# Two quantisation scale rows spread by TensorE instead of through memory, and the load queue in another order

## The chip, the cores and the metric

One Trainium2 chip; the program runs on all 8 of its cores at once. Each core handles one of 8 batch rows (128 tokens of width 256) with the same weights, and there is no exchange between cores. The metric is the device time in microseconds of the slowest core.

## What is computed

The reference is a stack of two gated layers. Layer 0 is an attention with 32 query heads of width 8, followed by a feed-forward with quantised and dequantised weights; layer 1 is an attention through a latent of width 64 with 16 heads and a feed-forward with 4-bit weights. Cut to what the change touches:

```python
def _quant_dequant(v, axis):
    scale = jnp.maximum(jnp.max(jnp.abs(v), axis=axis, keepdims=True) / 127.0, 1e-08)
    return jnp.clip(jnp.round(v / scale), -127.0, 127.0) * scale
...
xq, w1q = _ste(x, axis=-1), _ste(w_gate_up, axis=-1)      # w_gate_up: 1408 x 256, one scale per row
gate_up = jnp.einsum('bsh,oh->bso', xq, w1q)
h = jax.nn.silu(gate_up[..., :704]) * gate_up[..., 704:]
hq, w2q = _ste(h, axis=-1), _ste(w_down, axis=-1)         # w_down: 256 x 704, one scale per row
return jnp.einsum('bsi,oi->bso', hq, w2q)
...
x = x + jnp.tanh(g_xattn[0]) * _L0_xattn_ref(_layernorm(x), ctx_512, ctx_512)
x = x + jnp.tanh(g_ffn[0]) * _L0_ffn_ref(_layernorm(x), ...)
x = x + jnp.tanh(g_xattn[1]) * _L1_xattn_ref(_layernorm(x), ctx_512, ...)
x = x + jnp.tanh(g_ffn[1]) * _L1_ffn_ref(_layernorm(x), ...)   # 4-bit weights: (q - 7.5) * scale, plus LoRA and biases
```

## The kernel before, in words

Everything of a core stays in SBUF. Tokens lie on the 128 partitions; the order on each engine is written out by hand, and semaphores join them. There are four stages in a row: attention 0, feed-forward 0, attention 1, feed-forward 1.

**Loads.** SyncE (SP) issues every load, in program order, on one queue; each transfer is spread over the core's 16 DMA engines. Up to the first piece of Wq (`load_wq(0)`) nothing is waited for. After it, before the change, come in this order: the way of the first scale row through memory with the second piece of Wq inside it, the start of the second scale row, a wait for the last transposed block of the first feed-forward's weights (`w1T_full`, 6), the codes of the last layer's up weights (`upq`, 1024 KB, into the place that the first feed-forward's weights leave free) and their scales (`ups`, four pieces of 256 KB, each row read by 64 partitions), then what attention 1 needs (`wq_s` pieces 2 and 3, `kcq_s` 0 to 3 of 384 KB, the rotary table, `wqrT_s`), then fifteen small loads of the last layer, of which `tb` is the last, and at the end the down weights (`dnq`, `dns`).

**The scale rows.** The weights are quantised with one scale per output row. Output rows of a weight lie on partitions (11 blocks of 128 for w1, 2 for w2), so the scales come out as columns `w1c[:, 1, :]` (128 x 11) and `w2c[:, 1, :]` (128 x 2). The results of the products have the output rows on the free axis, so the scales are needed as one long row, the same on all partitions: `w1s_b` (128 x 1408) and `w2s_b` (128 x 256). Before the change TensorE transposes the columns, ScalarE copies them out (`w1sT`, `w2sT`), a transfer writes them to device memory, and another reads that row back into all 128 partitions.

**Who waits.** VectorE multiplies by `w1s_b` at L727 and L729. ScalarE multiplies `w2s_b` by the gate at L524; behind it on ScalarE stand the copies `hqT` (L527), on which the down product of feed-forward 0 rests (`W2T`), and VectorE uses `w2s_b` at L741. VectorE turns the up codes into weights at L754 (`WU`), behind a wait for all five of `upq` and `ups` (`l_up`); behind it on VectorE stands the rotary step `rope(n)` (L769, L771) of attention 1. ScalarE casts the LoRA rows at L567 (`lu_part`) behind a wait for all small loads (`l_small`, one semaphore for the lot); VectorE goes on with L815, and behind that stands `rope(4)`.

**TensorE's order around the change.** Values of attention 0 (`values0`), its output transposes, then six rounds `gate_up_weights(r)` that transpose w1 (each followed by a copy on ScalarE, L472), `keys1(0)` of attention 1, the two transposes of the quantised input (`xqm`), and the products of feed-forward 0. In attention 1 the order is `queries1(0)`, `queries1(1)`, `big(0)`, `queries1(2)`, `big(1)`, `queries1(3)`, `big(2)`, where `big(n)` needs `kcq_s` and, from n = 2 on, the bank that `rope(n - 2)` has read.

Of the kernel before, what the change touches and what calls it, by code (L numbers as in the profile page):

```python
# [5 lines left out]
ACT = mybir.ActivationFunctionType  # L6
ALU = mybir.AluOpType
X = mybir.AxisListType.X
F32 = mybir.dt.float32
# [71 lines left out]
def stacked_ffn_attention_kernel(nc, x, ctx_kv, consts, shift_masks, g_xattn, g_ffn, w1, w2, wkr, wqr, wqr_t, wo_t, kckv, wq_t, kcq, rope_q,  # L81
                                 up_a, up_b, dn_a, dn_b, b_up, b_dn, upq_t, ups_t, dnq_t, dns_t, out):
    with ExitStack() as stack:
        def sb(name, shape, dt=F32):
            return stack.enter_context(nc.sbuf_tensor(name, shape, dt))
# [39 lines left out]
        w1sT, w2sT = sb("w1sT", [OC, P]), sb("w2sT", [2, P])  # L125
# [87 lines left out]
        w2_scaled, w2q_ready, w2sT_full = sem("w2_scaled"), sem("w2q_ready"), sem("w2sT_full")  # L213
        w1T_full, w1T_ready, w1s_full, w1sT_ready, w1s_ready = sem("w1T_full"), sem("w1T_ready"), sem("w1s_full"), sem("w1sT_ready"), sem("w1s_ready")
        w2T_full, w2T_ready, w2sT_ready, w2s_loaded, w2s_ready, spread_out = sem("w2T_full"), sem("w2T_ready"), sem("w2sT_ready"), sem("w2s_loaded"), sem("w2s_ready"), sem("spread_out")
# [54 lines left out]
        scale_rows = [nc.dram_tensor(n, (rows, P), F32, kind="Internal").ap() for n, rows in (("w1_scale_row", OC), ("w2_scale_row", 2))]  # L270
# [4 lines left out]
        def _(sp):  # L275
# [27 lines left out]

            sp.wait_ge(w1sT_ready, 1)
            load(scale_rows[0], w1sT[:], spread_out)
            load_wq(1)
            sp.wait_ge(spread_out, 16)
            load(w1s_b, scale_rows[0].rearrange("c p -> (c p)").partition_broadcast(P), w1s_ready)
            sp.wait_ge(w2sT_ready, 1)
            load(scale_rows[1], w2sT[:], spread_out)  # L310

            sp.wait_ge(w1T_full, WROUNDS)
            load(upq.rearrange("p (c h) -> p c h", c=DC), upq_t.rearrange("(c p) h -> p c h", p=P), l_up)
            sp.wait_ge(spread_out, 32)
            load(w2s_b[:], scale_rows[1].rearrange("c p -> (c p)").partition_broadcast(P), w2s_loaded)
            for b in range(D // BLK):
                load(WU[(b % 2) * BLK:(b % 2 + 1) * BLK, (b // 2) * FH:(b // 2 + 1) * FH], ups_t[b].partition_broadcast(BLK), l_up)
            load_wq(2)
            load_kcq(0)
            load(rope_s[0:HALF], rope_q, l_rope)  # L320
            load(wqrT_s[:], wqr_t, l_wqrT)
            load_kcq(1)
            load_wq(3)
            load_kcq(2)
# [10 lines left out]
            load(tb[:], b_dn.partition_broadcast(P), l_small)  # L335

# [90 lines left out]
        def _(act):  # L427
# [55 lines left out]
            act.wait_ge(w1s_full, 1)  # L483
            sc.copy(w1sT[:], bank[4][0:OC, 0:P]).then_inc(w1sT_ready, 1)
# [7 lines left out]
            act.wait_ge(w2sT_full, 1)  # L492
            sc.copy(w2sT[:], bank[4][0:2, P:2 * P]).then_inc(w2sT_ready, 1)
# [28 lines left out]
            act.wait_ge(w2s_loaded, 16)  # L522
            act.wait_ge(gates_ready, 2)
            sc.activation(w2s_b[:], w2s_b[:], ACT.Copy, scale=tf[:, 0:1]).then_inc(w2s_ready, 1)  # L524
# [75 lines left out]
        def _(dve):  # L600
# [123 lines left out]
            dve.wait_ge(w1s_ready, 16)  # L724
# [143 lines left out]
        def _(pe):  # L868
# [123 lines left out]
            pe.wait_ge(w1_scaled, 2)  # L992
            pe.wait_ge(n2_ready, 1)
            tr(bank[4][0:OC, 0:P], w1c[:, 1, :]).then_inc(w1s_full, 1)
# [22 lines left out]

            outputs0(0)
            outputs0(1)
            for r in range(WROUNDS):  # L1020
                gate_up_weights(r)
                if r in (1, 3):
                    pe.wait_ge(n2_ready, 2)
                    for h in (r + 7, r + 8):
                        fold_out(h)

            pe.wait_ge(w2_scaled, 1)
            pe.wait_ge(w1sT_ready, 1)
            tr(bank[4][0:2, P:2 * P], w2c[:, 1, :]).then_inc(w2sT_full, 1)
# [24 lines left out]
            pe.wait_ge(w2sT_ready, 1)  # L1054
# [306 lines left out]
```

## Time and profile before

| | |
|---|---|
| time, median of 3 runs | 105.91 us (104.03 to 107.91) |
| profiled execution: span of the slowest core (core 4) | 104.0 us |
| spans of the eight cores in it | 96.8 to 104.0 us |
| TensorE busy | 85.5 us (82%) |
| VectorE, ScalarE, GpSimd busy | 61.5, 44.3, 29.5 us |
| DMA | 15.99 MB, mean 154 GB/s |

The time of a run is that of its slowest core from the first to the last instruction, so the profiled execution's own time is its span, 104.0 us, at the low end of the three runs. Busy shares are averages over stages with different limits. What decides here is which wait ends last at each place, and for the transfers when each was issued and when it landed.

### The profile page before, as it was taken

To read this page: it belongs to the slowest core of one execution; us is meant where nothing else is said; L and a number is where in the kernel's file an instruction comes from. 1 tells how busy PE (TensorE), PEld (TensorE's weight loads), DVE (VectorE), ACT (ScalarE), POOL (GpSimd) and SP (SyncE) were. 2 spreads that over 40 slices of the span, in tenths; PEclk is the share of its full clock that TensorE was granted. 3 is DMA by queue.
4 is the path that set the end of the run, shared out by engine and by line. 5 is a ranking of instruction groups with operands and counts; after the bars stand their busy time and mean duration, and the time that the engine had idled before them with its cause. 6 is when DMAs were issued, how large, how long until landed. Compare 5 with 4: busy or idle time off the path is not lost.

```text
span 104.0 us, 1752 instructions; the slowest of 8 cores (96.8 to 104.0 us)
## 1 busy us (share of the span) xinstructions
PE 85.5 (82%) x637; PEld 61.2 (59%) x637; DVE 61.5 (59%) x152; ACT 44.3 (43%) x123; POOL 29.5 (28%) x56
## 2 busy tenths in 40 slices
PE   0891986999999998409989999685499999899990
PEld 0761662333176775103789888683485957589790
DVE  0369795549668498103399851099757599954011
ACT  4020441646585995029532220343672986003210
POOL 5784000008935000000065950324847000020000
PEclk9999679555699999965599999999957999999999
DMA  2499998994049489899999998998200000000001
GB/s 63 92 329 224 215 303 315 339 337 171 31 130 256 113 202 210 38 271 227 325 212 319 336 185 108 260 220 191 67 6 0 0 0 0 0 0 0 6 0 50
DMA packets 10574, 15.99 MB, mean 154 GB/s; under 512 B 2515, under 2 KB 7072, under 8 KB 10438
## 3 DMA queue, kind: packets, MB, share of 16 engines
q1 hardware_dynamic: 10566, 15.89, 59.9%
q8 instruction: 5, 0.08, 0.4%
q14 instruction: 3, 0.02, 0.1%
HBM read 15.75 MB, written 0.14 MB: 153 GB/s over the span
## 4 chain that ended last, share of the span: by engine, by line
PE 40%; SPq 25%; DMA 20%; ACT 5%; DVE 5%; issue 4%; DVEq 0%
SPq L277 25%; PE PB L870 22%; DMA kckv_s<-in_kckv 12%; PE PA L870 11%; DMA tb<-in_b_dn 7%; PE PA L873 6%; ACT arena L547 2%; DMA w_scale_row<-w2sT 1%; ACT lu_part L567 1%; DVE nm L790 1%; ACT W1T L472 1%; PE PB L873 1%; DVE arena L802 1%; DVE arena L769 1%; DVE mx L788 1%
## 5 line engine op out<-in xcount | busy, mean ns | idle before, releaser
L870 PE MATMUL PB<-arena,kcq_s 128*96 128x128 f32 x64 | 9.4, 295 | 2.7 <-ACT arena L537 2.7
L353 POOL TENSOR_TENSOR rv<-rv,neghalf 128x1 f32<-128x1 f32 x4 | 2.2, 556 | 33.1 <-DVE rv L615 33.1
L411 POOL TENSOR_TENSOR arena<-arena 96x512 f32<-96x512 f32 x7 | 8.8, 1262 | 7.1 <-DVE arena L771 7.1
L870 PEld LDWEIGHTS PB<-arena,kcq_s 128*96 128x96 f32 x64 | 8.1, 178 | 3.5 <-ACT arena L537 3.1
L870 PE MATMUL PB<-x 128*128 128x256 f32 x16 | 7.3, 604 | 2.9 <-DMA x<-in_x 2.9
L397 POOL TENSOR_SCALAR arena<-arena,w1c 128x256 f32<-128x256 f32 x11 | 5.0, 479 | 14.8 <-DVE w1c L638 14.8
L870 PE MATMUL PA<-xT,wq_s 128*128 128x128 f32 x64 | 8.6, 280 | 0.4 <-DVE xT L749 0.4
L870 PEld LDWEIGHTS PA<-xT,wq_s 128*128 128x128 f32 x64 | 7.7, 191 | 1.0 <-issue 0.9
L873 PE MATMUL PA<-cst,arena 128*128 128x128 f32 x48 | 7.5, 293 | 0.5 <-DVE arena L735 0.3
L873 PEld LDWEIGHTS PA<-cst,arena 128*128 128x128 f32 x48 | 5.6, 148 | 3.3 <-issue 1.2
L769 DVE TENSOR_TENSOR arena<-PB,rope_s 96x512 f32<-96x512 f32 x8 | 5.5, 683 | 2.7 <-PE PB L870 2.5
L870 PE MATMUL PA<-arena 48*128 48x128 bf16 (+2 forms) x72 | 6.4, 319 | 0.2 <-ACT arena L440 0.2
L870 PEld LDWEIGHTS PB<-x 128*128 128x128 f32 x16 | 4.4, 304 | 3.5 <-DMA x<-in_x 2.9
L870 PEld LDWEIGHTS PA<-arena 48*128 48x128 bf16 (+1 forms) x72 | 3.1, 119 | 5.5 <-issue 4.1
L870 PE MATMUL PB<-wo_s,kckv_s 128*64 128x256 f32 x24 | 5.2, 526 | 1.2 <-DMA kckv_s<-in_kckv 1.2
L771 DVE TENSOR_TENSOR arena<-PB,rope_s 96x256 f32<-96x256 f32 x16 | 5.9, 408 | 0.0
L669 DVE TENSOR_REDUCE mx<-PA 128x8 f32<-128x1024 f32 x4 | 4.8, 1222 | 1.7 <-PE PA L870 1.7
L547 ACT ACTIVATE arena<-PA,nm,rv 128x128 f32<-128x128 f32 x10 | 4.5, 463 | 2.6 <-DVE nm L790 2.6
L459 ACT ACTIVATE arena<-PA 128x1024 f32<-128x1024 f32 x4 | 4.1, 1024 | 2.8 <-PE PA L870 2.7
L870 PE MATMUL PA<-W2T,arena 128*128 128x256 bf16 (+1 forms) x6 | 1.6, 412 | 4.3 <-ACT arena L527 4.3
L537 ACT COPY arena<-PA 128x256 f32<-128x256 f32 x8 | 2.9, 375 | 5.2 <-PE PA L870 5.2
L865 DVE SCALAR_TENSOR_TENSOR yo<-PB,rv,xb 128x128 f32<-128x128 f32 x2 | 0.7, 352 | 6.4 <-PE PB L870 6.4
(225 smaller groups left out, 190.6 us busy)
## 6 DMA issues: line engine op xcount, KB each, us to landing
wq_s<-in_wq_t SPq DMA_DIRECT2D x4, 512.0 KB, 12.7
kcq_s<-in_kcq SPq DMA_DIRECT2D x4, 384.0 KB, 13.6
wo_s<-in_wo_t SPq DMA_DIRECT2D x2, 512.0 KB, 9.1
wo_s<-in_wo_t SPq DMA_DIRECT2D x1, 1024.0 KB, 11.5
arena<-in_upq_t SPq DMA_DIRECT2D x1, 1024.0 KB, 6.7
arena<-in_ups_t SPq DMA_DIRECT2D x4, 256.0 KB, 11.0
wo_s<-in_dnq_t SPq DMA_DIRECT2D x1, 1024.0 KB, 10.9
wo_s<-in_dns_t SPq DMA_DIRECT2D x2, 512.0 KB, 11.1
```

The lines of the kernel that those rows point to most:

```text
L277: sp.dma_start(dst, src).then_inc(s, 16)
L353: gp.tensor_tensor(rv[n][:, 1:2], rv[n][:, 0:1], neghalf[:], ALU.pow).then_inc(ln_pow, 1)
L397: gp.tensor_scalar(w1_in[:, k, :], w1_in[:, k, :], w1c[:, 2, k:k + 1], MAGIC, ALU.mult, ALU.add).then_inc(w1q_ready, 1)
L411: gp.tensor_tensor(qr[n % QR_RING][0:HALF], qr[n % QR_RING][0:HALF], tt[n % TT_RING][0:HALF], ALU.add).then_inc(qr_ready[n], 1)
L459: sc.activation(PT[:, 2 * kp:2 * kp + 2, :].rearrange("p k c -> p (k c)"), PA[kp % 2][:], ACT.Exp, scale=SC0).then_inc(exp0_done, 1)
L537: sc.copy(qT[:, 2 * n:2 * n + 2, :], rope_stack(query_bank[n][:, 0:2 * P])).then_inc(ql_ready, 1)
L547: ins = sc.activation(P1[:, k, :], score_of(k), ACT.Exp, bias=nm1[:, k:k + 1], scale=rv[2][:, 4:5], accum_out=rs1[:, k:k + 1])
L669: v.tensor_reduce(mx0v[:, kp // PAIRS, :, kp % PAIRS, :], PA[kp % 2][:].rearrange("p (e g s) -> p e g s", e=2, s=P), X, ALU.max).then_inc( ...
L769: v.tensor_tensor(dst, q, cos.unsqueeze(1).broadcast_to([HALF, 2, 2 * P]), ALU.mult)
L771: ins = v.tensor_tensor(other[:, :, a * P:(a + 1) * P], q[:, :, (1 - a) * P:(2 - a) * P], rope_s[0:HALF, 1, a].unsqueeze(1).broadcast_to([ ...
L870: return nc.tensor.matmul(out_, lhsT, rhs, start=start, stop=stop, skip_group_check=True)
L873: return nc.tensor.transpose(out_, in_, ident)
```

## The change

The two trips through device memory go, with their buffers, semaphores and waits. In their place TensorE multiplies: with one column of scales, repeated 128 times, as the stationary operand, and the identity as the moving one, each product of 128 x 128 puts 128 scales on the free axis of every partition at once. Eleven such products make `w1s_b`, in three groups (4, 4, 3) between the rounds `gate_up_weights`, each group in the same bank and copied out by ScalarE before the next; two make `w2s_b`, and ScalarE multiplies by the gate as it copies. VectorE's wait `w1s_ready` counts three copies instead of a transfer. The two transposes of the scale columns go.

SP's queue has no wait between `load_wq(0)` and the small loads; the loads of attention 1 come first, then the small loads, then the wait for `w1T_full` with `upq` and `ups` behind it, then the down weights.

```diff
@@ -122,7 +122,6 @@
-        w1sT, w2sT = sb("w1sT", [OC, P]), sb("w2sT", [2, P])
...
@@ -267,7 +266,6 @@
-        scale_rows = [nc.dram_tensor(n, (rows, P), F32, kind="Internal").ap() for n, rows in (("w1_scale_row", OC), ("w2_scale_row", 2))]
...
@@ -300,28 +298,14 @@
                 load(kcq_s[:, g * GH:(g + 1) * GH, :], kcq[:, g * GH:(g + 1) * GH, :], l_kcq[g])
 
             load_wq(0)
-
-            sp.wait_ge(w1sT_ready, 1)
-            load(scale_rows[0], w1sT[:], spread_out)
+            load_kcq(0)
             load_wq(1)
-            sp.wait_ge(spread_out, 16)
-            load(w1s_b, scale_rows[0].rearrange("c p -> (c p)").partition_broadcast(P), w1s_ready)
-            sp.wait_ge(w2sT_ready, 1)
-            load(scale_rows[1], w2sT[:], spread_out)
-
-            sp.wait_ge(w1T_full, WROUNDS)
-            load(upq.rearrange("p (c h) -> p c h", c=DC), upq_t.rearrange("(c p) h -> p c h", p=P), l_up)
-            sp.wait_ge(spread_out, 32)
-            load(w2s_b[:], scale_rows[1].rearrange("c p -> (c p)").partition_broadcast(P), w2s_loaded)
-            for b in range(D // BLK):
-                load(WU[(b % 2) * BLK:(b % 2 + 1) * BLK, (b // 2) * FH:(b // 2 + 1) * FH], ups_t[b].partition_broadcast(BLK), l_up)
+            load(rope_s[0:HALF], rope_q, l_rope)
+            load_kcq(1)
+            load(wqrT_s[:], wqr_t, l_wqrT)
             load_wq(2)
-            load_kcq(0)
-            load(rope_s[0:HALF], rope_q, l_rope)
-            load(wqrT_s[:], wqr_t, l_wqrT)
-            load_kcq(1)
+            load_kcq(2)
             load_wq(3)
-            load_kcq(2)
             load_kcq(3)
 
             load(lu_a1[:], up_a, l_small)
@@ -333,6 +317,11 @@
             for c in range(P // LRP):
                 load(ld_b[c * LRP:c * LRP + LR, :], dn_b, l_small)
             load(tb[:], b_dn.partition_broadcast(P), l_small)
+
+            sp.wait_ge(w1T_full, WROUNDS)
+            load(upq.rearrange("p (c h) -> p c h", c=DC), upq_t.rearrange("(c p) h -> p c h", p=P), l_up)
+            for b in range(D // BLK):
+                load(WU[(b % 2) * BLK:(b % 2 + 1) * BLK, (b // 2) * FH:(b // 2 + 1) * FH], ups_t[b].partition_broadcast(BLK), l_up)
 
             sp.wait_ge(n2_full, 4)
             load(dnq.rearrange("p (c d) -> p c d", c=HC), dnq_t.rearrange("(c p) d -> p c d", p=P), l_dn)
@@ -480,8 +469,6 @@
             exp0(2)
             exp0(3)
             values0(0)
-            act.wait_ge(w1s_full, 1)
-            sc.copy(w1sT[:], bank[4][0:OC, 0:P]).then_inc(w1sT_ready, 1)
             act.wait_ge(l_gates, 32)
             sc.activation(tx[:], gx[:], ACT.Tanh).then_inc(gates_ready, 1)
             sc.activation(tf[:], gf[:], ACT.Tanh).then_inc(gates_ready, 1)
@@ -489,8 +476,14 @@
             fold_out(1)
             for r in range(WROUNDS):
                 gate_up_weights(r)
-            act.wait_ge(w2sT_full, 1)
-            sc.copy(w2sT[:], bank[4][0:2, P:2 * P]).then_inc(w2sT_ready, 1)
+                if r % 2 == 0:
+                    g = r // 2
+                    a, b = g * 512, min(g * 512 + 512, FO)
+                    act.wait_ge(w1s_full, g + 1)
+                    sc.copy(w1s_b[:, a:b], bank[4][:, 0:b - a]).then_inc(w1s_ready, 1)
+            act.wait_ge(w2s_full, 1)
+            act.wait_ge(gates_ready, 2)
+            sc.activation(w2s_b[:], bank[4][:, 0:D], ACT.Copy, scale=tf[:, 0:1]).then_inc(w2s_ready, 1)
 
             def keys1(a):
                 act.wait_ge(krT_full, a + 1)
@@ -519,9 +512,6 @@
             down_weights(2)
             keys1(1)
 
-            act.wait_ge(w2s_loaded, 16)
-            act.wait_ge(gates_ready, 2)
-            sc.activation(w2s_b[:], w2s_b[:], ACT.Copy, scale=tf[:, 0:1]).then_inc(w2s_ready, 1)
             for i in range(2):
                 act.wait_ge(hqT_full, i + 1)
                 sc.activation(hqT[:, 2 * i:2 * i + 2, :], rope_stack(hqT_bank[i][:, 0:2 * P]), ACT.Copy, bias=-MAGIC).then_inc(hqT_ready[i], 1)
@@ -721,7 +711,7 @@
                 dve.wait_ge(xqT_full, c + 1)
                 v.tensor_scalar(xqT[:, c, :], xqT_bank[c], MAGIC, None, ALU.subtract).then_inc(xqT_ready, 1)
 
-            dve.wait_ge(w1s_ready, 16)
+            dve.wait_ge(w1s_ready, 3)
             for i, (a, b) in enumerate(GPARTS):
                 dve.wait_ge(gate_full, i + 1)
                 v.scalar_tensor_tensor(gs[:, a:b], gate_at[i], qx[:, 1:2], w1s_b[:, a:b], ALU.mult, ALU.mult).then_inc(gs_ready, 1)
@@ -989,9 +979,6 @@
             pe.wait_ge(krT0_ready, 1)
             values0(0)
 
-            pe.wait_ge(w1_scaled, 2)
-            pe.wait_ge(n2_ready, 1)
-            tr(bank[4][0:OC, 0:P], w1c[:, 1, :]).then_inc(w1s_full, 1)
             values0(1)
 
             def gate_up_weights(r):
@@ -1015,18 +1002,33 @@
                         ins = tr(down_bank[r][0:w, at:at + P], w2_in[:, oc, c * P:c * P + w])
                 ins.then_inc(w2T_full, 1)
 
+            def gate_up_scales(g):
+
+                if g == 0:
+                    pe.wait_ge(w1_scaled, 2)
+                    pe.wait_ge(n2_ready, 1)
+                else:
+                    pe.wait_ge(w1s_ready, g)
+                for i, k in enumerate(range(4 * g, min(4 * g + 4, OC))):
+                    ins = mm(bank[4][:, i * P:(i + 1) * P], w1c[:, 1, k:k + 1].broadcast_to([P, P]), ident)
+                ins.then_inc(w1s_full, 1)
+
             outputs0(0)
             outputs0(1)
             for r in range(WROUNDS):
                 gate_up_weights(r)
+                if r % 2 == 0:
+                    gate_up_scales(r // 2)
                 if r in (1, 3):
                     pe.wait_ge(n2_ready, 2)
                     for h in (r + 7, r + 8):
                         fold_out(h)
 
             pe.wait_ge(w2_scaled, 1)
-            pe.wait_ge(w1sT_ready, 1)
-            tr(bank[4][0:2, P:2 * P], w2c[:, 1, :]).then_inc(w2sT_full, 1)
+            pe.wait_ge(w1s_ready, 3)
+            for oc in range(2):
+                ins = mm(bank[4][:, oc * P:(oc + 1) * P], w2c[:, 1, oc:oc + 1].broadcast_to([P, P]), ident)
+            ins.then_inc(w2s_full, 1)
 
             def fold_T(r):
 
@@ -1051,7 +1053,7 @@
             pe.wait_ge(xq_ready, 1)
             for c in range(DC):
                 tr(xqT_bank[c], xqm[:, c * P:(c + 1) * P]).then_inc(xqT_full, 1)
-            pe.wait_ge(w2sT_ready, 1)
+            pe.wait_ge(w2s_ready, 1)
             pe.wait_ge(w2q_ready, 2)
             down_weights(0)
             for half, parts, at, full in ((0, GPARTS, gate_at, gate_full), (1, FPARTS, [PA[1][:, a:b] for a, b in FPARTS], up_full)):
```

SP's queue before, behind the first piece of Wq. In it `arena<-w1_scale_row` is `w1s_b`, and `arena<-in_upq_t` and `arena<-in_ups_t` are `upq` and `ups`.

```order
L277 DMA wq_s<-in_wq_t 128x2x512
L277 DMA w1_scale_row<-w1sT 11x128
L277 DMA wq_s<-in_wq_t 128x2x512
L277 DMA arena<-w1_scale_row 128x1408
L277 DMA w2_scale_row<-w2sT 2x128
L277 DMA arena<-in_upq_t 128x2x1024
L277 DMA w2s_b<-w2_scale_row 128x256
L277 DMA arena<-in_ups_t 64x1024 x4
L277 DMA wq_s<-in_wq_t 128x2x512
L277 DMA kcq_s<-in_kcq 128x768
```

SP's queue after, from the third piece of Wq to the up scales; ahead of it stand, with no wait, `kcq_s` 0, Wq piece 1, the rotary table, `kcq_s` 1 and `wqrT_s`.

```order
L275 DMA wq_s<-in_wq_t 128x2x512
L275 DMA kcq_s<-in_kcq 128x768
L275 DMA wq_s<-in_wq_t 128x2x512
L275 DMA kcq_s<-in_kcq 128x768
L275 DMA lu_a1<-in_up_a 128x32
L275 DMA lu_b<-in_up_b 16x1024 x6
L275 DMA lu_b<-in_b_up 6x1024
L275 DMA ld_a<-in_dn_a 128x8x16
L275 DMA ld_b<-in_dn_b 16x256 x4
L275 DMA tb<-in_b_dn 128x256
L275 DMA arena<-in_upq_t 128x2x1024
L275 DMA arena<-in_ups_t 64x1024 x4
```

The four transfers of scale rows are gone, the loads of attention 1 and the small loads have moved ahead, and `upq` and `ups` stand behind `tb`.

TensorE before, from the values of attention 0 to the transposes of the quantised input. `PA<-cst,arena` are the output transposes and those of w1, `w1c` and `w2c` the scales, `KRT,wkr_s` is `keys1(0)`.

```order
L873 MATMUL PB<-cst,w1c 11x128
L870 MATMUL PB<-arena,Vaug 32x512 x4
L873 MATMUL PA<-cst,arena 128x128 x16
L870 MATMUL PB<-wo_s,kckv_s 64x256 x2
L873 MATMUL PA<-cst,arena 128x128 x8
L870 MATMUL PB<-wo_s,kckv_s 64x256 x2
L873 MATMUL PA<-cst,arena 128x128 x6
L873 MATMUL PB<-cst,w2c 2x128
L870 MATMUL PB<-KRT,wkr_s 128x128 x4
L873 MATMUL PA<-cst,xqm 128x128 x2
```

TensorE after, over the same stretch.

```order
L863 MATMUL PA<-cst,arena 128x128 x12
L860 MATMUL PB<-cst,w1c 128x128 x4
L863 MATMUL PA<-cst,arena 128x128 x4
L860 MATMUL PB<-wo_s,kckv_s 64x256 x2
L863 MATMUL PA<-cst,arena 128x128 x4
L860 MATMUL PB<-cst,w1c 128x128 x4
L863 MATMUL PA<-cst,arena 128x128 x4
L860 MATMUL PB<-wo_s,kckv_s 64x256 x2
L863 MATMUL PA<-cst,arena 128x128 x4
L860 MATMUL PB<-cst,w1c 128x128 x3
L863 MATMUL PA<-cst,arena 128x128 x2
L860 MATMUL PB<-cst,w2c 128x128 x2
```

Thirteen products with the scales now stand between the transposes of w1 and ahead of `keys1(0)` and `xqm`, where two transposes stood.

## Rows read from the trace of the kernel before

**Rows 1.** The page: span and the shares by engine of the chain that ended last

```profile
span 104.0 us, 1752 instructions; the slowest of 8 cores (96.8 to 104.0 us)
...
PE 40%; SPq 25%; DMA 20%; ACT 5%; DVE 5%; issue 4%; DVEq 0%
```

**Rows 2.** Spans and granted TensorE clock of two of the cores

```profile
core 4: 104.0 us, clock 0.885
core 5: 96.8 us, clock 0.947
```

**Rows 3.** Core 4 in time: start, duration, what [idle before <-releaser]

```profile
46.11 0.51 ACT L524 ACTIVATE w2s_b<-w2s_b,tf 128x256 f32<-128x256 f32 x1 [5.58 <-DMA w2s_b<-w_scale_row]
...
46.94 1.57 PE L870 MATMUL PA<-W2T,arena 128*128 128x256 bf16 x6 [4.28 <-ACT arena L527]
```

**Rows 4.** Core 4, the last small load: the chain, ScalarE and VectorE

```profile
59.45 7.14 DMA tb<-in_b_dn
...
66.61 1.04 ACT L567 CAST lu_part<-lu_b 102x1024 bf16<-102x1024 f32 x1 [4.27 <-DMA tb<-in_b_dn]
...
67.69 1.60 DVE L815 SCALAR_TENSOR_TENSOR lu_b<-lu_part,sm,lu_b 102x1024 f32<-102x1024 bf16 x1 [4.86 <-ACT lu_part L567]
```

**Rows 5.** Core 5, the same cast and step

```profile
60.71 1.05 ACT L567 CAST lu_part<-lu_b 102x1024 bf16<-102x1024 f32 x1 [1.02 <-DMA tb<-in_b_dn]
...
61.79 1.60 DVE L815 SCALAR_TENSOR_TENSOR lu_b<-lu_part,sm,lu_b 102x1024 f32<-102x1024 bf16 x1 [1.62 <-ACT lu_part L567]
```

**Rows 6.** Core 4, TensorE in time

```profile
35.00 0.44 PE L873 MATMUL PA<-cst,xqm 128*128 128x128 f32 x2
...
52.46 2.02 PE L870 MATMUL PA<-xT,wq_s 128*128 128x128 f32 x16 [0.37 <-DVE xT L749]
```

**Rows 7.** Single transfers of core 4: issue (its start last), then us to landing

```profile
L277 SPq DMA_DIRECT2D wq_s<-in_wq_t x1: 2812/2812/2812, 13.8 to 13.8; - x1
...
DMA to landing us min/median/max: 13.9/13.9/13.9
...
L277 SPq DMA_DIRECT2D arena<-in_ups_t x1: 1729/1729/1729, 38.1 to 38.1; - x1
...
DMA to landing us min/median/max: 12.3/12.3/12.3
...
L277 SPq DMA_DIRECT2D kcq_s<-in_kcq x1: 432/432/432, 46.5 to 46.5; - x1
...
DMA to landing us min/median/max: 15.0/15.0/15.0
...
L277 SPq DMA_DIRECT2D wo_s<-in_dns_t x1: 637/637/637, 65.2 to 65.2; - x1
...
DMA to landing us min/median/max: 9.7/9.7/9.7
```

**Rows 8.** Single transfers of core 5, the last of `kcq_s` and of the down scales

```profile
L277 SPq DMA_DIRECT2D kcq_s<-in_kcq x1: 619/619/619, 42.8 to 42.8; - x1
...
DMA to landing us min/median/max: 14.8/14.8/14.8
...
L277 SPq DMA_DIRECT2D wo_s<-in_dns_t x1: 875/875/875, 59.0 to 59.0; - x1
...
DMA to landing us min/median/max: 12.1/12.1/12.1
```

**Rows 9.** Core 4, VectorE: the dequantised up weights and the first rotary step

```profile
52.88 2.32 DVE L754 SCALAR_TENSOR_TENSOR arena<-arena 128x2048 f32<-128x2048 int32 x1
...
55.67 0.69 DVE L769 TENSOR_TENSOR arena<-PB,rope_s 96x512 f32<-96x512 f32 x1
```

**Rows 10.** Core 5, the same two

```profile
45.00 2.29 DVE L754 SCALAR_TENSOR_TENSOR arena<-arena 128x2048 f32<-128x2048 int32 x1 [1.25 <-DMA arena<-in_ups_t]
...
51.36 0.69 DVE L769 TENSOR_TENSOR arena<-PB,rope_s 96x512 f32<-96x512 f32 x1 [3.75 <-PE PB L870]
```

**Rows 11.** Core 4 by stretches: busy us (x) by engine, granted clock, DMA share, GB/s

```profile
47.00:52.50 5.50, 5.13 (x27) 2.90 (x27) 2.16 (x8) 4.32 (x9) 0.00 (x0) 0.55 1.04 267
```

More of the change, by code:

```diff
@@ L212, in stacked_ffn_attention_kernel @@
         w1_scaled, w1q_ready = sem("w1_scaled"), sem("w1q_ready")
-        w2_scaled, w2q_ready, w2sT_full = sem("w2_scaled"), sem("w2q_ready"), sem("w2sT_full")
-        w1T_full, w1T_ready, w1s_full, w1sT_ready, w1s_ready = sem("w1T_full"), sem("w1T_ready"), sem("w1s_full"), sem("w1sT_ready"), sem("w1s_ready")
-        w2T_full, w2T_ready, w2sT_ready, w2s_loaded, w2s_ready, spread_out = sem("w2T_full"), sem("w2T_ready"), sem("w2sT_ready"), sem("w2s_loaded"), sem("w2s_ready"), sem("spread_out")
+        w2_scaled, w2q_ready, w2s_full = sem("w2_scaled"), sem("w2q_ready"), sem("w2s_full")
+        w1T_full, w1T_ready, w1s_full, w1s_ready = sem("w1T_full"), sem("w1T_ready"), sem("w1s_full"), sem("w1s_ready")
+        w2T_full, w2T_ready, w2s_ready = sem("w2T_full"), sem("w2T_ready"), sem("w2s_ready")
         xq_ready, xqT_full, xqT_ready, gate_full, up_full = (sem(n) for n in ("xq_ready", "xqT_full", "xqT_ready", "gate_full", "up_full"))
```

## The prediction

> **What bounds the kernel now.** I read the page's chain first. It gives TensorE 40%, and SP's queue and the transfers 25% and 20% [rows 1]: nearly half of what ended last is loading. The spans of the cores say the same in another way: one program, equal work, and 7.2 us between core 4 and core 5 [rows 2]. So the next views are the waits for transfers, in time, on a late core and on an early one.
>
> Core 4 has two that reach the end. ScalarE stands 5.58 us for the second scale row before L524, and TensorE's down product, which needs the copies behind L524, stands 4.28 us [rows 3]. Later ScalarE stands 4.27 us at L567 for the last small load, `tb`, and VectorE's L815 stands behind it with `rope(4)` after that [rows 4]. On core 5 that second wait is only 1.02 us [rows 5], but its first rotary step stands 3.75 us, and ahead of it L754 stands 1.25 us for the up scales [rows 10]. Every one of these is the same thing: between 40 and 67 us the load queue is behind, and each core pays for it in another place.
>
> **What the change removes.** (1) The wait of 5.58 us at L524 and what hangs on it: `w2s_b` now comes from two products and a copy far ahead of need. After the stall TensorE also runs at half its clock: 0.55 granted from 47.0 to 52.5 us, the level of 1.2 GHz for most of it [rows 11]. (2) The waits for `tb`, 4.27 us on core 4 and 1.02 on core 5 [rows 4, 5]: the small loads move ahead of `upq` and `ups`. (3) SP's own waits after the first piece of Wq, so that the queue runs on while feed-forward 0 prepares its weights. (4) The wait of core 5 for attention 1's weights ahead of the rotary step.
>
> **What it adds on TensorE.** Thirteen products of 128x128 in f32. The nearest row is `queries1`, the same form: eight products, x16 in the trace, in 2.02 us [rows 6], so 0.25 us each and 3.3 us in all. They stand ahead of `keys1(0)` and of the transposes of `xqm`, which core 4 starts at 35.00 [rows 6] with TensorE not idle before it, so the whole 3.3 us goes on the path into feed-forward 0. Bounds: nothing, if TensorE had that much slack on a core whose VectorE is late, and 6.6 us at half the clock. I take 3.3. On ScalarE three copies of up to 512 columns are added and L524 is moved forward; the nearest row is L524, 0.51 us for 256 columns [rows 3], so at most 1.0 us each and 3 us in all, between six copies that wait for TensorE anyway: hidden by the same 3.3 us.
>
> **Where the engines would be.** Core 4 starts L754 at 52.88 [rows 9]. Less 5.58, plus 3.3, gives 50.6 us, a little earlier if the clock does not fall. If only the engines counted, the rest would follow: from L754 to `rope(0)` 2.8 us [rows 9]; from `rope(0)` at 55.67 to L815 at 67.69 [rows 4, 9] 12.0 us, less the 4.27 that goes, 7.75; from L815 to the end 36.3. That makes 50.6 + 2.8 + 7.75 + 36.3 = 97.4 us.
>
> **What the move puts late.** The engines are not alone at L754: it waits for `upq` and `ups`, and these are now behind 3648 KB of attention 1's weights (three pieces of Wq at 512, four of `kcq_s` at 384, `wqrT_s` 384 and the rotary table 192) and behind the fifteen small loads. Their landing I sum from transfers that stood back to back in the trace, since a queue kept full should pass them at the same pace. Core 4 [rows 7]:
> - The first piece of Wq, issued at 13.8, lands 13.9 us later, at 27.7. It stays where it is.
> - From the landing of `ups` (38.1 + 12.3 = 50.4) to that of the last `kcq_s` (46.5 + 15.0 = 61.5) are 11.1 us, for the same loads without one piece of Wq: 3136 KB. For 3648 KB that is 12.9 us.
> - From there to `tb` (66.6, [rows 4]) are 5.1 us for the small loads.
> - From `tb` to the last of the down weights (65.2 + 9.7 = 74.9) are 8.3 us for 2048 KB. `upq` and `ups` are 2048 KB too, half of it a row read by many partitions like the down scales.
>
> The sum is 27.7 + 12.9 + 5.1 + 8.3 = 54.0 us. Core 5 [rows 5, 8, 10] gives 45.0 to 57.6, so 12.6 and with the piece of Wq 14.7; 3.1 to `tb` at 60.7; 10.4 to the last down weights at 71.1: on the same start 55.9 us. SP is not what holds it: in core 4 `tb` was issued 7.1 us ahead of its landing [rows 4], so SP would come to the new wait for `w1T_full` near 45.7 - 7.1 = 38.6 us, when TensorE, at `xqm` by 35.0 + 3.3, has passed it.
>
> So the likeliest course is that the load queue stays the bound and that the waits gather in one place: VectorE stands at L754 from about 50.6 (earlier on the early cores) to 54.0 to 55.9. Behind it stand `rope(0)`, and then `big(2)` on TensorE, which needs the bank that `rope(0)` reads. The shift of 3.3 us on TensorE costs nothing in this course; the cover is this very wait.
>
> **The sum.** By core 4's rows: 54.0 + 2.8 + 7.75 + 36.3 = 100.9 us. By core 5's, which has had a stall before its rotary steps as all cores would now: from 51.36 to L815 at 61.79, less 1.02, 9.4 us, and 35.0 to its end: 55.9 + 2.8 + 9.4 + 35.0 = 103.1 us. Between them 102.0 us, against the profiled execution's 104.0. The median of the runs is 1.9 us above that execution. The longer executions are presumably longer in waits of the kind that is removed, so I add only 0.5 and forecast 102.5 us for a median of 105.91.
>
> **A rule against the row.** The queue moves 3136 KB in 11.1 us on core 4, 289 GB/s [rows 7]. The Trainium skill (HBM Reference, Specifications (TRN2)) says that with both cores of a pair streaming each gets about 358 GB/s. By that figure, as an estimate from that page, the roughly 6.5 MB behind 27.7 us would take some 18 us and `ups` would land near 46, ahead of L754. No row here shows such a pace over this mix, so it is the first rival rather than the sum.
>
> **The rivals.**
> 1. The transfers are hidden. A queue that never runs dry may pass these loads faster than beside the broadcasts of the scale rows, which are gone. It decides from a landing of `ups` before 50.6 us, 3.4 us less than the sum. Then the engines' 97.4 us hold, 96.1 with core 5's end of 35.0; for the median I say 97.5. For it speaks that the scale rows' 832 KB, one row read 128 times, leave the queue of all eight cores; against it, that the stretches summed here lie behind those reads already, and that two cores give sums within 2 us of each other.
> 2. Slower than before. One mechanism: `ups` lands after 58 us. With the worst of the parts, 27.7 + 14.7 + 5.1 + 10.4 = 57.9, then 2.8, 9.4 and 36.3, it gives 106.4 us. It breaks even with 104.0 at a landing of 55.5 with those same later parts, and is 2% slower (108.0 for the median) only beyond 59. For it speaks that an early core, which needed `ups` at 45.0, now waits ten microseconds there and its TensorE goes cold; against it, that the end is then the same for all cores and the late one gains.
> 3. The products bind. If TensorE ran them at half the clock, 6.6 us, and the transfers were hidden, the end would be 97.4 + 3.3 = 100.7 us. This can't be told from the likeliest by the time alone, only by what L754 waited for.
>
> That `w2s_b` is ready in time needs no rival: its two products end before `keys1(0)`.
>
> **How the numbers follow.** The likeliest course has 0.50 (its own range 99.5 to 105), the first rival 0.25, the second 0.15 and the third 0.10. Faster by over 2%, which is what a measurement of this kernel can about tell, means below 103.8 us: all of the first and third, 0.35, and of the likeliest half, 0.26, makes 0.61. The rest of the likeliest and a little of the second lie within 2%, 0.29; slower than 108 is 0.10. The range goes from 96.5, the first rival with core 5's end, to 106.5, the second: about 0.15 is left out.
>
> **What would show it.** In the profile after: no wait at L524's successor or at L567; one wait on VectorE at L754's successor for `in_ups_t` that ends between 53 and 57 us on all cores; spans of the eight cores within 3 us of each other; a loading share near full from 4 us to about 60 us without the gap; TensorE's granted clock low around 55 us instead of 50. I am wrong if `ups` lands before 51 (the pace) or if the wait sits at the products' copies or at `kcq_s` (the order).

## The result and the profile after

The changed kernel takes 109.4 us, median of 4 runs (108.45 to 111.53), against 105.42 us (104.03 to 107.91, 4 runs) for the kernel before on the same chip: a ratio of 1.0407, 95% interval 1.0259 to 1.0554. It is slower, and above the range of 96.5 to 106.5 us. Of the cases of the prediction only the second rival had it slower, with a span of 106.4 us where 107.8 is measured. The prediction was wrong. Ratios here and below are of undisturbed runs; where too few pairs of them were left for one, medians and ranges stand instead.

In the profile after, the slowest core is core 5. The page's first line answers to the one in [rows 1], and its chain has turned from TensorE to the load queue:

```profile
span 107.8 us, 1797 instructions; the slowest of 8 cores (97.5 to 107.8 us)
...
SPq 42%; PE 17%; DVE 15%; DMA 11%; ACT 9%; issue 4%; DVEq 0%
```

Lines have moved: L754 is now L744, L769 is L759, L815 is L805, L567 is L557, L722 is L712. VectorE of core 5, in time, with the steps that answer to [rows 4, 9, 10]:

```profile
39.91 0.49 DVE L712 TENSOR_SCALAR arena<-PA 128x128 bf16<-128x128 f32 x2 [4.45 <-PE PA L863]
...
59.84 2.29 DVE L744 SCALAR_TENSOR_TENSOR arena<-arena 128x2048 f32<-128x2048 int32 x1 [9.02 <-DMA arena<-in_ups_t]
...
62.49 0.69 DVE L759 TENSOR_TENSOR arena<-PB,rope_s 96x512 f32<-96x512 f32 x1
...
72.40 1.94 DVE L805 SCALAR_TENSOR_TENSOR lu_b<-lu_part,sm,lu_b 102x1024 f32<-102x1024 bf16 x1 [0.49 <-ACT lu_part L557]
```

TensorE of core 5 behind that wait:

```profile
63.98 1.99 PE L860 MATMUL PB<-arena,kcq_s 128*96 128x128 f32 x8 [8.00 <-DVE arena L761]
```

VectorE was ready for L744 at 59.84 - 9.02 = 50.8 us, and stood nine microseconds for `in_ups_t`; TensorE then stood eight. The waits that the change set out to remove are gone: L557 waits for no load, and the scale copies do not wait for a transfer. Against core 4 before, L744 starts 59.84 - 52.88 = 7.0 us later [rows 9]; from there to the end it is 48.0 us instead of 51.1, 3.2 us less (the wait for `tb` that went was 4.27 [rows 4]; TensorE at half its clock, below, takes part of it back). The difference, 3.8 us, is the whole rise of the span.

Where the transfers were, on core 5 and on core 2 (the earliest, span 97.5, which waits 1.00 us at L744). Stretch, busy us by engine, granted clock, DMA share, GB/s:

```profile
30.00:43.00 13.00, 12.56 (x97) 9.84 (x96) 7.06 (x24) 10.40 (x25) 2.36 (x4) 1.00 0.92 231
43.00:48.00 5.00, 4.71 (x43) 3.00 (x42) 3.21 (x8) 3.66 (x10) 0.00 (x0) 1.00 0.45 47
...
52.00:60.00 8.00, 3.99 (x37) 3.79 (x35) 0.16 (x1) 1.12 (x3) 0.21 (x1) 0.99 1.03 240
```

```profile
43.00:48.00 5.00, 4.71 (x44) 3.18 (x42) 3.57 (x9) 3.67 (x11) 0.00 (x0) 1.00 1.04 276
```

For five microseconds core 5's loads move 47 GB/s with a DMA share of 0.45. That is the stretch in which its small loads land. Core 2 is through them earlier and has 276 GB/s there. The single transfers of core 5 (issue, then us to landing), which answer to [rows 7, 8]: the first piece of Wq, the last `kcq_s`, and the last two of the up scales.

```profile
L275 SPq DMA_DIRECT2D wq_s<-in_wq_t x1: 2336/2336/2336, 14.8 to 14.8; - x1
...
DMA to landing us min/median/max: 15.8/15.8/15.8
...
L275 SPq DMA_DIRECT2D kcq_s<-in_kcq x1: 2300/2300/2300, 26.6 to 26.6; - x1
...
DMA to landing us min/median/max: 17.5/17.5/17.5
...
L275 SPq DMA_DIRECT2D arena<-in_ups_t x2: 769/1068/1368, 46.9 to 48.4; - x2
...
DMA to landing us min/median/max: 11.2/11.3/11.4
```

So `wq_s`'s first piece lands at 30.6, the last `kcq_s` at 44.1, and the up scales at 48.4 + 11.3 = 59.7. Between the last two, the semaphore of the small loads has its last update at 50.1: 6.0 us for the small loads, 9.6 for `upq` and `ups`.

### The profile page after: what moved, and what is told of

It is laid out like the page before. It is cut to its first block, busy times and chain, and to the rows that moved or that the text cites. A ratio compares the mean times of both kernels' runs of the same rounds, so it can differ in the third digit from the quotient of the medians.

```text
span 107.8 us, 1797 instructions; the slowest of 8 cores (97.5 to 107.8 us)
## 1 busy us (share of the span) xinstructions
PE 87.1 (81%) x661; PEld 63.4 (59%) x661; DVE 61.2 (57%) x152; ACT 45.7 (42%) x124; POOL 28.3 (26%) x56
## 4 chain that ended last, share of the span: by engine, by line
SPq 42%; PE 17%; DVE 15%; DMA 11%; ACT 9%; issue 4%; DVEq 0%
SPq L275 42%; PE PB L860 11%; DMA arena<-in_ups_t 11%; ACT arena L537 7%; PE PA L860 5%; DVE wo_s L799 2%; DVE arena L744 2%; DVE arena L759 2%; DVE nm L780 2%; DVE arena L761 2%; DVE mx L778 1%; DVE lu_slots L827 1%; ACT lu_part L557 1%; DVE mx L775 1%; DVE xh L833 0%
## 5 line engine op out<-in xcount | busy, mean ns | idle before, releaser
L860 PE MATMUL PB<-arena,kcq_s 128*96 128x128 f32 x64 | 10.1, 309 | 8.0 <-DVE arena L761 8.0
L860 PEld LDWEIGHTS PB<-arena,kcq_s 128*96 128x96 f32 x64 | 8.9, 191 | 8.6 <-issue 8.3
L860 PE MATMUL PA<-xT,wq_s 128*128 128x128 f32 x64 | 9.5, 298 | 0.4 <-DVE xT L739 0.4
L860 PEld LDWEIGHTS PA<-xT,wq_s 128*128 128x128 f32 x64 | 8.5, 209 | 1.1 <-issue 1.0
L860 PE MATMUL PB<-x 128*128 128x256 f32 x16 | 6.7, 562 | 2.9 <-DMA x<-in_x 2.9
L386 POOL TENSOR_SCALAR arena<-arena,w1c 128x256 f32<-128x256 f32 x11 | 5.0, 478 | 14.4 <-DVE w1c L628 14.4
L860 PE MATMUL PB<-wo_s,kckv_s 128*64 128x256 f32 x24 | 5.8, 576 | 3.6 <-DMA kckv_s<-in_kckv 3.6
L759 DVE TENSOR_TENSOR arena<-PB,rope_s 96x512 f32<-96x512 f32 x8 | 5.5, 681 | 4.1 <-PE PB L860 4.1
L744 DVE SCALAR_TENSOR_TENSOR arena<-arena 128x2048 f32<-128x2048 int32 x1 | 2.3, 2293 | 9.0 <-DMA arena<-in_ups_t 9.0
L531 ACT COPY qpT<-PB 128x128 f32<-128x128 f32 x4 | 1.1, 276 | 12.4 <-PE PB L860 12.4
## 6 DMA issues: line engine op xcount, KB each, us to landing
arena<-in_ups_t SPq DMA_DIRECT2D x4, 256.0 KB, 11.3
```

The lines of the kernel that those rows point to most:

```text
L386: gp.tensor_scalar(w1_in[:, k, :], w1_in[:, k, :], w1c[:, 2, k:k + 1], MAGIC, ALU.mult, ALU.add).then_inc(w1q_ready, 1)
L744: v.scalar_tensor_tensor(WU, upq, -7.5, WU, ALU.add, ALU.mult).then_inc(up_dequant, 1)
L759: v.tensor_tensor(dst, q, cos.unsqueeze(1).broadcast_to([HALF, 2, 2 * P]), ALU.mult)
L860: return nc.tensor.matmul(out_, lhsT, rhs, start=start, stop=stop, skip_group_check=True)
```

## The experiments

All changes are against the changed kernel. What the kernel before took on the chip of each group of runs is given beside the results, since levels differ between chips: 108.89 us for the first four (7 runs), 106.86 for the next four (13 runs), 108.31 for the last three (11 runs). Times of different chips are compared here only by way of their kernel before.

**The order of the loads undone, the products kept.**

```
             load_wq(0)
-            load_kcq(0)
             load_wq(1)
+            sp.wait_ge(w1T_full, WROUNDS)
+            load(upq...), load(ups...) x4
+            load_wq(2)
+            load_kcq(0)
...          # then rope_s, wqrT_s, kcq 1, wq 3, kcq 2, kcq 3, the small loads
```

> The changed kernel with the load order of before: behind the second piece of Wq come the wait for the transposed weights, the up codes and up scales, then the rest of attention 1's loads and the small loads. Only the scale rows still come from products. Theory A (the late landing of the up weights makes the change slow): the wait ahead of the dequantisation on VectorE, 9.0 us on the slowest core, falls to under 2 us, and the time to 99 to 103 us, below before, since the wait of 5.58 us for the second scale row stays away; the wait for the last small load of up to 4 us comes back. Theory B (the thirteen products and their three copies on TensorE's path make it slow, some 4 us, and the load order is neutral): the time stays at 107 to 110 us.

Measured: 105.78 us (105.02 to 108.93, 6 runs) against 108.89, medians 0.97. The wait at L744 is 2.54 us on core 5 and absent on the others, and the wait for `tb` is back; core 2, the slowest:

```profile
65.84 1.04 ACT L557 CAST lu_part<-lu_b 102x1024 bf16<-102x1024 f32 x1 [4.11 <-DMA tb<-in_b_dn]
```

Products without the new order are no slower than the kernel before, rather faster; on the same chip the new order with transposes (below) takes 110.31 us. The loss comes with the order. Two of my expectations missed: the wait at L744 was to be under 2 us, and the level, 99 to 103 us, was too low by about the 3 us that this chip's runs of before lie above the first ones.

**The up weights ahead of the small loads.**

```
             load_kcq(3)
+            sp.wait_ge(w1T_full, WROUNDS)
+            load(upq...), load(ups...) x4
             load(lu_a1[:], up_a, l_small)
...
             load(tb[:], b_dn.partition_broadcast(P), l_small)
-            sp.wait_ge(w1T_full, WROUNDS)
-            load(upq...), load(ups...) x4
```

> The changed kernel with the wait for the transposed weights, the up codes and the up scales moved ahead of the fifteen small loads, behind the last piece of attention 1's weights. Theory A: the up scales land 6 us sooner (the small loads took 6.0 us on the slowest core), near 53.5 us instead of 59.7, and the time falls by 5 to 7 us to 102 to 105 us, unless the small loads, now last, land after 62 us and make ScalarE wait. Theory B: no change, 108 to 110 us.

Measured: 102.85 us (102.22 to 103.66), ratio 0.9472 [0.9324, 0.9619]. The up scales land at 50.1 to 53.2 us on the eight cores instead of 52.2 to 60.0, the small loads at 54.4 to 58.5, and L744 waits 0 to 6.9 us instead of 1.0 to 14.3. The slow stretch went with the small loads. Core 6, the slowest, by stretches:

```profile
40.00:52.00 12.00, 10.94 (x100) 8.88 (x98) 4.38 (x17) 6.75 (x16) 1.37 (x3) 1.00 0.77 191
52.00:56.00 4.00, 0.00 (x0) 0.00 (x0) 2.67 (x4) 0.07 (x1) 0.00 (x0) 1.00 0.45 46
```

Now 46 GB/s at a share of 0.45 stand at 52 to 56 us, behind the up scales, where the small loads are, and there nobody waits for them.

**The dequantisation behind the rotary steps.** The order is that of the changed kernel, the wait is in another place.

```
-            dve.wait_ge(l_up, 16 * 5)
-            v.scalar_tensor_tensor(WU, upq, -7.5, WU, ...)
             rstd2 = inverse_root(2)
...
             for n in range(4):
                 rope(n)
+            dve.wait_ge(l_up, 16 * 5)
+            v.scalar_tensor_tensor(WU, upq, -7.5, WU, ...)
```

> The changed kernel with its load order, but VectorE dequantises the up weights behind the fourth rotary step instead of ahead of the first. Theory A: attention 1 no longer stands behind the up weights; queries, rotary steps and scores run as the loads of attention 1 allow, the 2.3 us of the dequantisation are at most added later, and the time is 99 to 102 us. Should the up scales land at 60 us as in the changed kernel, VectorE may still wait up to 2 us for them. Theory B: 107 to 110 us.

Measured: 102.74 us (101.61 to 104.28), ratio 0.9356 [0.912, 0.9592]. The up scales land no earlier (52.5 to 60.2), and still the spans are 97.0 to 99.8. VectorE of core 1, ready early, and then of core 0, ready late:

```profile
58.91 2.29 DVE L802 SCALAR_TENSOR_TENSOR arena<-arena 128x2048 f32<-128x2048 int32 x1 [3.56 <-DMA arena<-in_ups_t]
```

```profile
62.67 2.28 DVE L802 SCALAR_TENSOR_TENSOR arena<-arena 128x2048 f32<-128x2048 int32 x1
```

So the late landing costs what it does because four rotary steps and TensorE's scores stand behind it. With these in front of the wait, four cores do not wait at all and the other four, the early ones, 2.8 to 5.3 us. That is not quite free: core 4, which waits 5.3 us, has the longest span of this profile, 99.8. The 102.74 us lie a little above the 99 to 102 that I expected.

**Transposes in place of products**, in the order of the changed kernel.

```
-                    ins = mm(bank[4][...], w1c[:, 1, k:k + 1].broadcast_to([P, P]), ident)
+                    ins = tr(bank[4][...], w1c[:, 1, k:k + 1].broadcast_to([P, P]))
```

> The changed kernel with the thirteen products made as transposes of the repeated column instead of products with the identity as moving operand, in the same places. A transpose of 128x128 in f32 took 0.135 us in the trace of before against 0.25 us for a product, so TensorE's way to the quantised input is shorter by about 1.5 us. Theory A: no change within noise, 108 to 110 us, as VectorE only waits longer for the up scales. Theory B: 107 to 108 us, and the effect of the products is seen as 1.5 us.

Measured: 110.31 us (109.71 to 112.22), ratio 1.0136 [0.9976, 1.0296] to the kernel before on its chip. Against its own chip's kernel before this is less than the changed kernel's 1.04 and 1.03 on two other chips, but the intervals overlap, so the time alone can't say whether the transposes gain anything here. The trace of it shows the mechanism: L744 waits for the up scales on every core, 4.2 to 15.8 us, and they land at 52.7 to 60.9. VectorE's L712 starts after a wait of at most 3.07 us instead of 4.45:

```profile
39.60 0.49 DVE L712 TENSOR_SCALAR arena<-PA 128x128 bf16<-128x128 f32 x2 [3.07 <-PE PA L863]
```

As each core reaches L744 before the up scales have landed, time saved for TensorE ahead of it can only lengthen that wait. The products' price is covered there, as the prediction had it, by the waits and not by a difference of times.

**The changed kernel again**, as the base for the next run.

> The changed kernel itself once more, as the partner of the three others on the same chip. Both theories: about 4% above the kernel before, with VectorE's wait for the up scales between 4 and 12 us on the late cores.

Measured: 109.36 us (108.75 to 110.3), ratio 1.0304 [1.0163, 1.0445]. The first result stands on a second chip. The waits at L744 are 3.3 to 14.4 us. On its slowest core, core 2 (span 107.0), the stretch of the small loads is even emptier than on core 5 of the first profile:

```profile
44.50:49.00 4.50, 4.07 (x35) 2.63 (x34) 2.81 (x12) 4.09 (x9) 0.39 (x1) 1.00 0.17 31
```

For 4.5 us the DMA engines are busy a sixth of the time and move 31 GB/s, although SP issued `upq` at 43.6. What they wait for, the traces do not show.

**Only `tb` out of the small loads**, to the end of the queue.

```
-            load(tb[:], b_dn.partition_broadcast(P), l_small)
...
+            load(tb[:], b_dn.partition_broadcast(P), l_tb)      # behind the down scales
-            pool.wait_ge(l_small, 16 * NSMALL)
+            pool.wait_ge(l_tb, 16)
```

> The changed kernel with one load moved: the bias tb, one row of 1 KB read by all 128 partitions, goes from the end of the small loads to the very end of the queue, with a semaphore of its own. In the changed kernel its last landings took 4.5 us on the slowest core (45.6 to 50.1 us). Theory A1 (this row read 128 times holds up what stands behind it): the up scales land 3 to 4 us sooner, near 56 us, and the time falls by as much, to 105 to 107 us if the changed kernel is at 109.4. Theory A2 (the queue as a whole moves at its pace and no one load stands out): under 1 us.

Measured: 105.22 us (104.14 to 108.16, 12 runs), ratio 0.9882 [0.9797, 0.9966]. That is 4.1 us under the changed kernel on the same chip, and the intervals of the two lie apart. The time from the last `kcq_s` to the last small load falls from between 3.0 and 5.7 us to between 1.9 and 3.3 (means 4.5 and 2.5), and the up scales land at 50.5 to 55.8 instead of 54.5 to 59.4. One load of 1 KB, read into 128 partitions, is thus worth some 2 to 3 us of the queue where something waits behind it. On core 5 of the changed kernel it is issued here:

```profile
42.47 1.32 SPq L275 DMA_DIRECT2D tb<-in_b_dn  x1
```

Its reads land from 45.6 to 50.1 us, for 128 KB in all. On the eight cores of that profile the last 128 packets of 1 KB ahead of the up codes spread over 3.2 us (core 2) to 4.9 us (core 6).

**Late dequantisation and transposes together.**

> The kernel with the late dequantisation, and in it the thirteen products as transposes. With the wait for the up scales off attention 1's path, the products' price is no longer covered. If they are on the path: 1.5 us below the late dequantisation with products (ratio to before 0.936), so about 0.92. If something else is late there: no change, 0.93 to 0.94.

Measured: 105.88 us, 4 runs, one at 100.46 and three at 105.58 to 107.55, against 106.86. Such a spread tells nothing of 2 us; this experiment is inconclusive.

**All four: up weights ahead, dequantisation late, `tb` last, transposes**, on two chips.

> All four edits together on the changed kernel: up codes and scales ahead of the small loads, the dequantisation behind the fourth rotary step, tb last, transposes instead of products. Theory A: each takes a wait that the others leave, so no wait for a load of over 2 us is left behind 25 us, and the time is 0.90 to 0.92 of before. If the theory is wrong and the engines bind by now: as with the late dequantisation alone, 0.93 to 0.94.

> The kernel with all four edits once more, as partner of the next two on the same chip: 0.92 to 0.94 of before, the slowest core's span near 97 us.

Measured: 99.49 us (98.42 to 99.99, 6 runs) against 106.86, medians 0.931; and 99.32 us (98.02 to 100.65, 8 runs) against 108.31, medians 0.917. Even against the lowest single run of before on each chip (104.91 and 105.43) it is 0.95 and 0.94. No core waits for the up scales. But the cast at L557 still waits for the small loads that now stand behind them, on early cores, up to 3.3 us, so "no wait of over 2 us" did not come true, and neither did 0.90 to 0.92 on the first of the two chips. The page of the second:

```profile
span 97.5 us, 1771 instructions; the slowest of 8 cores (89.6 to 97.5 us)
...
PE 46%; DVE 20%; DMA 14%; ACT 9%; SPq 4%; issue 3%; DVEq 0%
```

The chain is TensorE's and VectorE's again. It has the lowest times of all versions, some 5 to 8% under the kernel before; but the late dequantisation alone has a ratio of 0.936 on another chip, and that the other three edits add anything to it is not shown.

**The same with products instead of transposes**, to see their price with the cover gone.

> The kernel with all four edits, but with the thirteen products in place of the transposes. Here the up scales no longer stand on attention 1's path, so nothing covers TensorE's work ahead of feed-forward 0. If the products' price is on the path: 1.5 us slower than the transposes, and TensorE starts the transposes of the quantised input 1.5 us later. If it is covered by something else: no difference within noise.

Measured: 101.17 us (100.75 to 101.47), ratio 0.9583 [0.9523, 0.9643]: 1.85 us above the transposes on the same chip. TensorE of core 1 in each, products (span 99.1; the slowest, core 2, has 99.2) and transposes (span 97.5, the slowest):

```profile
32.72 1.06 PE L860 MATMUL PB<-cst,w1c 128*128 128x128 f32 x8
...
35.22 1.06 PE L860 MATMUL PB<-cst,w1c 128*128 128x128 f32 x8
...
37.72 0.83 PE L860 MATMUL PB<-cst,w1c 128*128 128x128 f32 x6
...
39.21 0.68 PE L860 MATMUL PB<-cst,w2c 128*128 128x128 f32 x4 [0.44 <-ACT arena L483]
```

```profile
32.51 0.60 PE L863 MATMUL PB<-cst,w1c 128*128 128x128 f32 x4
...
34.55 0.60 PE L863 MATMUL PB<-cst,w1c 128*128 128x128 f32 x4
...
36.59 0.49 PE L863 MATMUL PB<-cst,w1c 128*128 128x128 f32 x3
...
37.91 0.40 PE L863 MATMUL PB<-cst,w2c 128*128 128x128 f32 x2 [0.60 <-ACT arena L483]
```

The 26 records of the 13 products take 3.63 us, the 13 transposes 2.09. The difference of 1.54 is what was expected, and the transposes of the quantised input start 1.6 us later (40.91 against 39.33); the rest of 1.85 is within the spread.

**The same with `tb` back among the small loads**, now behind the up scales.

> The kernel with all four edits, but tb stays the last of the small loads. If the row read 128 times is what holds up, the small loads land 2 to 4 us later, at 54 to 58 us, still ahead of the cast at about 60 us on most cores: under 1 us slower. If it were on the path of the late cores: 1 to 3 us slower.

Measured: 99.94 us (99.49 to 101.55), ratio 0.9463 [0.9423, 0.9504]: 0.6 us above the one with `tb` last, less than the runs of either differ among themselves, where with the up scales behind it the same move was worth 4.1. What the row costs depends on who stands behind it in the queue.

## Why the prediction was wrong, point by point

- **What bounds the kernel now.** Right: the load queue, with waits in another place on each core.
- **What the change removes.** Right: the stalls at L524 and for `tb`, and nothing takes their place there.
- **The products.** 3.3 us on TensorE's path were forecast. VectorE's wait ahead of L712 was 0.98 us before (core 4), and is 4.45 now (core 5), 3.5 more; and it costs nothing in this order, because the wait at L744 covers it. With the cover gone, replacing them by transposes gives 1.85 us.
- **Engines ready for L744 at 50.6 us.** 50.8 on core 5. But the readiness of the eight cores spreads from 44.3 to 52.0 us; the single number fits the late ones.
- **One wait at L744, ending between 53 and 57 us on all cores.** The place is right. The end was between 52.3 and 60.1, outside the band on four of the eight cores by over half a microsecond. This is where the prediction fails.
- **The step that failed** is the sum of the landings, taken at 54.0 to 55.9 us. The slowest core had 59.7, made up as: first piece of Wq 30.6 instead of 27.7; from there to the last `kcq_s` 13.5, within the forecast 12.9 to 14.7; the small loads 6.0 instead of 3.1 to 5.1; `upq` and `ups` 9.6, within 8.3 to 10.4. Two terms, the start and the small loads, lay outside all rows of the two cores read. The others lay inside, and I had put them together by typical values. The time of a run is that of the slowest of eight cores, so the worst of each term is what counts, not the middle. I had reached 57.9 that way as the second rival, and gave it 0.15. Two more of the eight cores of before would have given nearly all of the rest: the first piece of Wq landed at 28.8 on core 6, and core 3 took 5.9 us for the small loads, from the last `kcq_s` at 43.2 + 14.5 = 57.7 to the cast at 63.6:

```profile
L277 SPq DMA_DIRECT2D wq_s<-in_wq_t x1: 2565/2565/2565, 14.6 to 14.6; - x1
...
DMA to landing us min/median/max: 14.2/14.2/14.2
```

```profile
L277 SPq DMA_DIRECT2D kcq_s<-in_kcq x4: 429/569/708, 39.3 to 43.2; - x4
...
DMA to landing us min/median/max: 10.8/12.4/14.5
...
63.64 1.05 ACT L567 CAST lu_part<-lu_b 102x1024 bf16<-102x1024 f32 x1 [2.69 <-DMA tb<-in_b_dn]
```

  The worst of each term over all eight is 28.8 + 14.7 + 5.9 + 10.4 = 59.8, and the slowest cores had 59.7 and 60.0. That it comes so close is partly luck: the start was 1.8 us beyond the worst of before, the loads of attention 1 and the up weights 1.2 and 0.8 us inside theirs.
- **The first piece of Wq "stays where it is".** In the queue it does, but it landed at 27.6 to 30.6 us on the eight cores, against 26.5 to 28.8 before.
- **SP is not what holds it.** SP was to reach the new wait near 38.6 us. It issued `upq` at 39.0 to 43.8 us, on core 5 at 43.8, only 0.3 us before the last `kcq_s` landed; one issue among the small loads took it 5.5 us. From 44.5 to 45.5 us core 5's DMA engines were busy 7% of the time. Whether SP's issuing holds the queue there, or the reverse, is not shown.
- **The small loads** were sized from rows in which they stood last in a queue, 5.1 and 3.1 us. They are not a matter of bytes: the stretch moves 47 GB/s, and leaving out one row of 1 KB took 2.0 of 4.5 us off it. That the rows gave 3.1 on one core and 5.1 on the other should have been read as a sign of that.
- **A queue kept full passes them at the same pace.** For the loads of attention 1 nearly right: by their landings 3648 KB took 13.5 us on core 5, 277 GB/s against the 289 taken from the row. Behind them the share was not near full: 0.45 at 43 to 48 us. The Trainium skill (HBM Reference, Specifications (TRN2)) gives about 358 GB/s for each core of a streaming pair. The same core moves 356 GB/s from 16 to 20 us, in agreement with it, but 231 at 30 to 43 us and 240 at 52 to 60, with the DMA share at 0.92 or more in both:

```profile
16.00:20.00 4.00, 2.92 (x19) 1.10 (x19) 1.00 (x1) 0.27 (x1) 0.00 (x0) 0.50 0.93 356
```

- **The tail.** From L744 to the end 46.9 to 47.2 us were forecast, 48.0 measured: 2.65 to L759, 9.91 to L805, with TensorE at half its clock at the start of it (the x8 of `kcq_s` in 1.99 us, where core 0 has 1.04 at 53.46), 35.4 behind it.
- **From span to time.** Four runs lie 1.7 to 1.8 us above their slowest span (109.54 for 107.8, 108.45 for 106.7). So the span of 104.0 us in the profile before belongs to a run of near 105.8 us, a middling one and not the lowest of the three, and 0.5 was too little by 1.2 us. The forecast with it would have been 103.7.
- **Spans within 3 us.** They lie between 97.5 and 107.8. A common wait does not bring the cores together if each lands at its own time.

The second rival is what happened: `ups` after 58 us on three cores, which are the three slowest, with 106.4 us forecast for the span's sum and 107.8 measured. The first rival is refuted, with landings of 52.2 us or later. The third is refuted in this order, since L744 never started without waiting for the transfer.

What stays open: the order alone with the trips through memory kept was not tried, as those trips would need another engine's queue. Why the 128 reads of one 1 KB row spread over 3 to 5 us, and what the other small loads add, the runs do not settle. That the first piece of Wq lands later on some cores is seen, not explained: on core 5 it was issued at 14.8 and took 15.8 us.

## What to carry to other kernels

Where a load is moved behind others, sum its landing with the worst measured value of each term, over all the cores, and look for the small loads in between: their bytes do not give their price. Put a load that something early waits for ahead of small ones that nothing needs yet, and put a wait for a late load as far back in its engine's order as its consumer allows: that alone gave 0.936 of the kernel before here, where the changed kernel had 1.03 and 1.04 on two other chips. A removed wait is a gain only as long as the queue behind it does not carry the next one.

## What the runs showed of the hardware that was not expected

- One row of 1 KB read into 128 partitions on all eight cores spread over 3.2 to 4.9 us, at the end of the small loads, and moving it away shortened their stretch by 2.0 us. In the kernel before, the second scale row took 10.3 us from issue to landing.
- A transpose of a 128x128 f32 block with a broadcast input takes about 0.16 us where the product with the identity takes 0.28 (2.09 us for 13 against 3.63), both at a granted clock of 1.00.
- The front of a core can run at half the clock for a whole stage. In the changed kernel's profile TensorE of core 5 stood for `kckv_s`, and ran at 0.50 granted, the 1.2 GHz level, from 16 to 26 us:

```profile
17.08 1.12 PE L860 MATMUL PB<-wo_s,kckv_s 128*64 128x256 f32 x4 [3.60 <-DMA kckv_s<-in_kckv]
```

  The same four take 0.65 us on core 6, after a wait of 1.10. Five of eight cores had 0.50 from 20 to 26 us in that profile, and L712 on them starts at 38.3 to 41.1 us; the three at 1.00 start it at 33.4 to 34.6. In the profile before it was one core of eight, core 4, the slowest. In the changed order the early cores waited that time off at L744 (11.6 to 14.3 us, against 1.0 to 9.0 on the five), so it did not set the end. In the fastest version it seems to: cores 1, 4 and 7, at 0.50 there, have spans of 96.9 to 97.5, the other five 89.6 to 95.3, and core 0, at 1.00 all along, the 89.6. In the two profiles with the old order of loads (the kernel before, and the products with the order undone) one core each has 0.50 or 0.51 from 20 to 26 us, in the eleven with a new order three to six have it. That speaks for the load order, but no experiment tests what makes that wait long, and the cause is open.
